# Two column-copied tiles of h rows in each chunk of a graph attention kernel, in place of one in every second chunk

## The diff under test

From chunk 5 on both tiles of group 12 of each chunk (in the last chunk one) come by column copies, so GpSimd gathers 30 tiles of a full chunk in place of 32 and 31 in turn. A chunk then has eight batches of 32 copies, two chunks ahead: six on ScalarE, behind its exponentials, and two on VectorE, one behind each half of the sums that it adds. `cols` has four buffers in use in place of two. GpSimd's two waits a chunk from 5 on are gone, and what is left is the wait for a free quarter of the buffer. `add_cols` moves behind `make_near`, and TensorE's `bond_scores` from ahead of the probabilities to behind the sums.

```diff
-LEAD = 5
...
 COL_G = 12
-COL_FIRST, COL_STEP = 7, 2
-COL_BUFS = 2
+COL_FIRST = 5
+COL_BUFS = 4
 COL_BATCH = 32
-COL_PART = P // COL_BATCH // COL_STEP
-assert COL_PART * COL_STEP * COL_BATCH == P and COL_G % 2 == 0
+COL_BATCHES = (6, 2)
+COL_ROUND = sum(COL_BATCHES)
 
 
 def col_tiles(c):
 
-    return [(0, COL_G)] if c >= COL_FIRST and (c - COL_FIRST) % COL_STEP == 0 and c < NCH - 1 else []
+    if c < COL_FIRST:
+        return []
+    return [(j, COL_G) for j in range(1 if c == NCH - 1 else EPP)]
...
             def keep_step(c, at):
 
-                if c >= LEAD:
-                    keep_step_late(c, at)
-                elif c == RAW + 2:
+                if c == RAW + 2:
...
-            def keep_step_late(c, at):
-
-                last = c == NCH - 1
-                if at == 1:
-                    pool.wait_ge(sums_made, 2 * (c - 1))
-                elif at == (13 if last else 17):
-                    pool.wait_ge(p_turned, c - (c == LEAD or last))
-                elif last and at == 22:
-                    pool.wait_ge(sums_made, 2 * c)
...
             def load_cols(c):
 
-                n, part = divmod(c - COL_FIRST + 1 + COL_STEP, COL_STEP)
...
-                cc = COL_CHUNKS[n]
-                for r0 in range(part * COL_PART * COL_BATCH, (part + 1) * COL_PART * COL_BATCH, COL_BATCH):
-                    for i, r in enumerate(col_regs(cc, r0, r0 + COL_BATCH, ENG.Activation), r0):
+                b0 = COL_ROUND * (c - COL_FIRST + 2)
+                for cc, j, r0 in col_batches[b0:b0 + COL_BATCHES[0]]:
+                    n = cols_upto(cc - 1) + j
+                    if n >= COL_BUFS:
+                        act.wait_ge(cols_added, n - COL_BUFS + 1)
+                    for i, r in enumerate(col_regs(cc, j * P + r0, j * P + r0 + COL_BATCH, ENG.Activation), r0):
                         copied = nc.scalar.activation(view(cols[0:HALF, n % COL_BUFS, 0, i:i + 1], [[P, H]]),
                                                       view(acc[CP:P, 0, bass.ds(r, 1)], [[NACC, H]]), ACT.Copy)
                     copied.then_inc(cols_ok, 1)
...
                     turn(c + 1, 1)
-                    bond_scores(c + 1)
                 pe.wait_ge(open_exp, c + 1)
...
                 if c + 1 < NCH:
-                    if c + 1 < RAW:
-                        bond_scores(c + 1)
+                    bond_scores(c + 1)
                     near_scores(c + 1)
...
             def add_cols(c):
 
-                j, g = col_tiles(c)[0]
-                n = COL_CHUNKS.index(c)
-                dve.wait_ge(bt_in[c % 2], 16 * (c // 2 + 1))
-                dve.wait_ge(cols_ok, (n + 1) * P // COL_BATCH)
-                step(v.tensor_copy(cols[HALF:F, n % COL_BUFS, 0, :], cols[0:HALF, n % COL_BUFS, 1, :]))
-                at = bt[c % 2][0:F, g // 2, j * P:(j + 1) * P]
-                v.tensor_tensor(at, at, cols[0:F, n % COL_BUFS, 0, :], ALU.add).then_inc(cols_added, 1)
+                if col_tiles(c):
+                    dve.wait_ge(bt_in[c % 2], 16 * (c // 2 + 1))
+                    dve.wait_ge(cols_ok, col_batches_upto(c)[0])
+                    dve.wait_ge(cols_dve_ok, col_batches_upto(c)[1])
+                for j, g in col_tiles(c):
+                    n = (cols_upto(c - 1) + j) % COL_BUFS
+                    step(v.tensor_copy(cols[HALF:F, n, 0, :], cols[0:HALF, n, 1, :]))
+                    at = bt[c % 2][0:F, g // 2, j * P:(j + 1) * P]
+                    v.tensor_tensor(at, at, cols[0:F, n, 0, :], ALU.add).then_inc(cols_added, 1)
+
+            def load_cols(c, i):
+
+                if c == COL_FIRST - 2:
+                    dve.wait_ge(cols_table_in, 32)
+                b0 = COL_ROUND * (c - COL_FIRST + 2) + COL_BATCHES[0] + i
+                for cc, j, r0 in col_batches[b0:b0 + 1]:
+                    n = cols_upto(cc - 1) + j
+                    if n >= COL_BUFS:
+                        dve.wait_ge(cols_added, n - COL_BUFS + 1)
+                    for i, r in enumerate(col_regs(cc, j * P + r0, j * P + r0 + COL_BATCH, ENG.DVE), r0):
+                        copied = v.tensor_copy(view(cols[0:HALF, n % COL_BUFS, 0, i:i + 1], [[P, H]]),
+                                               view(acc[CP:P, 0, bass.ds(r, 1)], [[NACC, H]]))
+                    copied.then_inc(cols_dve_ok, 1)
...
-                    if c + 1 < NCH and col_tiles(c + 1):
-                        add_cols(c + 1)
                     if c >= RAW:
                         make_e(c, NQ - 1)
...
                 if c + 1 < NCH:
                     make_near(c + 1)
+                    add_cols(c + 1)
...
                             added.then_inc(sums_added, 1)
+                    if i < COL_BATCHES[1] and COL_FIRST - 2 <= c < NCH - 2:
+                        load_cols(c, i)
                     if g1 == 8 and RAW <= c + 1 < NCH:
                         make_e(c + 1, 2 if c + 1 < NCH - 1 else 1)
```

More of the change, by code:

```diff
@@ L57, with cols_upto, col_batches_upto @@
 COL_G = 12
-COL_FIRST, COL_STEP = 7, 2
-COL_BUFS = 2
+COL_FIRST = 5
+COL_BUFS = 4
 COL_BATCH = 32
-COL_PART = P // COL_BATCH // COL_STEP
-assert COL_PART * COL_STEP * COL_BATCH == P and COL_G % 2 == 0
+COL_BATCHES = (6, 2)
+COL_ROUND = sum(COL_BATCHES)
 def col_tiles(c):
-    return [(0, COL_G)] if c >= COL_FIRST and (c - COL_FIRST) % COL_STEP == 0 and c < NCH - 1 else []
-COL_CHUNKS = [c for c in range(NCH) if col_tiles(c)]
+    if c < COL_FIRST:
+        return []
+    return [(j, COL_G) for j in range(1 if c == NCH - 1 else EPP)]
+def cols_upto(c):
+    return sum(len(col_tiles(i)) for i in range(c + 1))
+def col_batches_upto(c):
+    n = cols_upto(c) * P // COL_BATCH
+    return n - n // COL_ROUND * COL_BATCHES[1], n // COL_ROUND * COL_BATCHES[1]
 def row_tiles(c):
@@ L157, in gnn_kernel @@
         row_tile = sb("row_tile", [P, ROW_BUFS, FH])
-        cols = sb("cols", [P, 4, H, P])
+        cols = sb("cols", [P, COL_BUFS, H, P])
         raw_mv = sb("raw_mv", [P, 2, EPP, CG])
@@ L321, in gnn_kernel @@
         cols_ok = sem("cols_ok")
+        cols_dve_ok = sem("cols_dve_ok")
         cols_added = sem("cols_added")
@@ L449, in far_regs @@
                 skip_runtime_bounds_check_because="src and dst hold numbers of nodes")[1]
+        col_batches = [(c, j, r0) for c in range(NCH) for j, g in col_tiles(c) for r0 in range(0, P, COL_BATCH)]
+        assert len(col_batches) <= COL_ROUND * (NCH - COL_FIRST)
         def col_regs(c, o0, o1, which):
@@ L845, in chunk @@
                         z_keep_halves(b)
-                load_cols(c)
+                if COL_FIRST - 2 <= c < NCH - 2:
+                    load_cols(c)
             def root_table():
@@ L959, in bond_scores @@
                 if col_tiles(c):
-                    pe.wait_ge(cols_added, COL_CHUNKS.index(c) + 1)
+                    pe.wait_ge(cols_added, cols_upto(c))
                 for i in range(CG // 2):
```

## The computation

```python
h = relu(layernorm(x))
h_edge = ((h[src] + edge_attr) @ W).reshape(-1, 2, 64)
el = einsum('ehd,hd->eh', h_edge, attn_l)
er = einsum('nhd,hd->nh', (h @ W).reshape(-1, 2, 64), attn_r)
s = leaky_relu(el + er[dst], 0.2)
ex = exp(s - segment_max(s, dst)[dst])
alpha = ex / segment_sum(ex, dst)[dst]
ft = segment_sum(h_edge * alpha[..., None], dst).mean(heads)
out = x + relu(batchnorm(ft))
```

## Baseline

| | us |
|---|---|
| median of 3 runs (2382.82 to 2395.15) | 2392.62 |
| the profiled execution: its own time | 2385.23 |
| its span in the trace | 2383.5 |
| GpSimd busy | 1465.0 (61%) |
| VectorE busy | 1143.3 (48%) |
| TensorE matmuls busy | 1067.3 (45%) |
| ScalarE busy | 489.5 (21%) |
| in the chain that ended last: "issue" | 46% of the span |
| in the chain that ended last: TensorE | 21% of the span |

### One profiled run, no edit

The page is one execution under the profiler, slowest core; times in us unless marked ns, Lnnn a source line. Parts: engine busy times, 40 slices in busy tenths (PEclk is TensorE's granted clock), DMA queues, the critical chain, the costliest instruction groups (busy, mean ns, idle before and its releaser), DMA issues.

```text
span 2383.5 us, 25091 instructions
## 1 busy us (share of the span) xinstructions
PE 1067.3 (45%) x6252; PEld 744.7 (31%) x6252; DVE 1143.3 (48%) x3283; ACT 489.5 (21%) x2927; POOL 1465.0 (61%) x1558
## 2 busy tenths in 40 slices
PE   1526444443444453444344443444444444435436
PEld 1414333332323232333223232323332333323325
DVE  5766544443444354445434443544454445434437
ACT  2320121122122212211221222122112212221102
POOL 6666556666666666666666666666666666666650
PEclk9857766766676666667666766776676667666657
DMA  6532212222222222222222222222222222222125
GB/s 186 145 80 77 74 47 53 75 50 51 71 56 50 50 78 50 52 49 78 50 51 57 71 50 51 76 51 50 50 78 50 51 50 78 50 51 72 29 58 135
DMA packets 72959, 156.70 MB, mean 66 GB/s; under 512 B 28756, under 2 KB 33376, under 8 KB 66160
## 3 DMA queue, kind: packets, MB, share of 16 engines
q0 software_dynamic: 49536, 52.31, 13.1%
q1 hardware_dynamic: 22162, 99.02, 12.4%
q10 hardware_dynamic: 1112, 3.73, 0.6%
HBM read 143.71 MB, written 9.80 MB: 64 GB/s over the span
## 4 chain that ended last, share of the span: by engine, by line
issue 46%; PE 21%; DVE 11%; another core or an unknown queue 7%; ACTq 6%; ACT 4%; SPq 1%; DVEq 0%; DMA 0%
PE po L1053 9%; ACTq L825 5%; PE p_s L962 4%; ACT cols L825 4%; PE p_s L982 3%; PE pt L952 2%; ACTq L453 1%; DVE acc L1534 1%; DVE onehot L1324 1%; DVE work L1183 1%; PE p_q L902 1%; SPq L564 1%; DVE ohT_i L1330 0%; DVE p_r L1452 0%
## 5 line engine op out<-in xcount | busy, mean ns | idle before, releaser
L681 POOL DMA_INDIRECT work<-h_tab,srcI x1477 | 1395.3, 945 | 839.7 <-issue 423.7
L1053 PE MATMUL po<-scaled,work 128*65 128x64 f32 x3104 | 378.9, 295 | 986.9 <-issue 983.3
L1053 PEld LDWEIGHTS po<-scaled,work 128*65 128x65 f32 x3104 | 340.9, 210 | 1027.9 <-issue 1026.6
L825 ACT ACTIVATE cols<-acc 32x2 f32 x2688 | 375.7, 202 | 810.6 <-issue 809.1
L1534 DVE TENSOR_TENSOR acc<-acc,po 65x64 f32 x776 | 168.6, 217 | 654.3 <-remote 624.6
L1506 DVE TENSOR_TENSOR scaled<-onehot,p_m 128x2048 f32<-128x2048 f32 x48 | 109.8, 2287 | 359.6 <-remote 358.2
L962 PE MATMUL p_s<-work,wpair 128*32 128x256 f32 x784 | 233.2, 464 | 51.5 <-DVE p_r L1452 26.5
L838 ACT ACTIVATE fexp<-fdif 1x2 f32<-1x2 f32 x49 | 9.9, 203 | 829.2 <-issue 670.6
L982 PE MATMUL p_s<-ohT_i,er_st 128*32 128x256 f32 x392 | 157.7, 571 | 11.0 <-DVE er_st L1332 6.4
L962 PEld LDWEIGHTS p_s<-work,wpair 128*32 128x32 f32 x784 | 99.6, 133 | 175.3 <-issue 96.1
L952 PE MATMUL pt<-ident,work 128*128 128x128 f32 x784 | 138.1, 317 | 27.1 <-DVE work L1183 16.3
(11 more groups left out here) (214 smaller groups left out, 975.5 us busy)
## 6 DMA issues: line engine op xcount, KB each, us to landing
work<-in_ea_t SPq DMA_DIRECT2D x49, 1024.0 KB
ohT_i<-in_dst_n SPq DMA_DIRECT2D x49, 512.0 KB
work<-h_tab,srcI POOLq DMA_INDIRECT x1477
acc<-hT_tab SPq DMA_DIRECT2D x2, 1562.5 KB
h_tab<-acc SPq DMA_DIRECT2D x1, 2887.5 KB
work<-in_x SPq DMA_DIRECT2D x1, 2800.0 KB
out<-work SPq DMA_DIRECT2D x5, 448.0 KB
acc<-in_x ACTq DMA_DIRECT2D x3, 672.0 KB
```

The costliest lines, as they stand in the source:

```text
L681: pool.indirect_dma_start(out=row, out_offset=None, in_=x if c < RAW else h_tab, in_offset=bass.IndirectOffsetOnAxis(ap=srcI[:, c, j, g:g ...
L825: copied = nc.scalar.activation(view(cols[0:HALF, n % COL_BUFS, 0, i:i + 1], [[P, H]]), view(acc[CP:P, 0, bass.ds(r, 1)], [[NACC, H]]), AC ...
L1053: m = mm(bank[0:F1, w0:w0 + H * WIN], edge[c % 2][:, j, g, :], scaled[:, j * CG + g, :, :].rearrange("p h w -> p (h w)"), start=(j == 0), ...
```

## Timing with the edit

Slower: a run takes 16.9% more time than it did.

The changed kernel took 2796.25 us, the median of 10 runs (2789.21 to 2810.51), against 2394.07 us of 10 runs of the kernel before (2381.45 to 2404.18): 1.169 times as long, with a 95% interval of 1.165 to 1.172. The profiled execution spans 2791.2 us.

What follows compares the result with a forecast made beforehand. The prediction took ScalarE's six batches, slowed by gathers to 48 us, with VectorE's second batch partly on the path, as the bound: 48.4 us a chunk, 2 more than now, +86 us over 43 chunks, so 2480 us, range 2300 to 2760.

Steps and rivals of the forecast that it cites:

- Gathers slow the other engines' instructions, and pauses let them catch up: While GpSimd gathers, ScalarE's copies come 1.2 us apart; during GpSimd's pauses they run close together.
- A chunk takes 46.4 us now: From chunk 5 on in the kernel before, the time from one chunk's first gather behind its sums wait to the next's.
- Six batches on ScalarE are 33.6 us undisturbed, and would just fit: Per chunk on ScalarE: each batch 1.9 us of register loads and 3.7 us of copies, fitting if nothing were slow.
- Some 12 of the 192 copies would be slow, so 48 us a chunk and 2480 us: ScalarE's copies in a chunk: some 12 at 1.2 us each bring its six batches from 33.6 to 48 us.
- The change removes both paced waits, 8.2 us a chunk: GpSimd's two waits between gathers, 8.2 us a chunk in the kernel before, go with the change.
- VectorE's second batch lies partly on the path, 7 us: Between the last sums and the next chunk's edges, VectorE's 32 copies at 0.217 us take 7 us, partly on the path.
- The other side: four short pauses, 44 us a chunk and 2290 us: Rival: GpSimd's four short buffer waits let others proceed, chunk follows gathers to 44 us; faster by over 0.5%, chance 0.36.

## Afterwards

### Why the prediction was right in its direction and too small

The main cause of the 402 us is that the change puts 192 column copies a chunk on ScalarE, each of two instructions, beside gathers that slow every step from one instruction to the next. With ScalarE's copies alone left out the changed kernel took 2556 us, 241 us less; with VectorE's left out as well it took 2567 us. With the gathers left out instead, 32 copies ran in 3.51 us throughout and the kernel took 1950 us. The other 173 us stand without any copy: GpSimd's gathers, no longer held by two waits a chunk, come in longer bursts, and these slow TensorE. The waits put back in the kernel without copies brought 2242 us, below the kernel before; TensorE's bond scores and VectorE's add of the columns put back to their old places there brought 92 us. The two parts do not add up, since with the copies in place the same waits cost 304 us more (3100 us). So the copies are worth 229 us without the waits and 858 us with them.

*Gathers slow the other engines' instructions, and pauses let them catch up.* Right, and the reason for the direction. In the changed kernel a register operation of 0.046 us took 0.70 us beside gathers.

*A chunk takes 46.4 us now.* That was one of the shorter chunks; 41 of them took 47.2 us on average.

*Six batches on ScalarE are 33.6 us undisturbed, and would just fit.* Right: without gathers they took 32.8 us.

*Some 12 of the 192 copies would be slow, so 48 us a chunk and 2480 us.* This is the step that failed, by its size. The changed kernel has 33 slow copies a chunk. They and two register loads among them take 29 us, some 21 more than the 7.6 that they take undisturbed, where the forecast added 14.4. That is about 7 of the 7.4 us by which a chunk of 55.8 us exceeds the forecast 48.4. Over 41 chunks the 7.4 us make some 300 us of the 316 between 2480 and 2796. A count of 12 had no row behind it, and the rows of the kernel before gave more. In its chunk from 1223.4 us 19 of 64 copies were slow, three singly and then 16 in 15 us, behind 31 that had run fast:

```profile
1239.71 0.31 ACT L825 ACTIVATE cols<-acc 32x2 f32 x2 [0.47 <-issue]
...
1254.62 0.20 ACT L825 ACTIVATE cols<-acc 32x2 f32 x1 [0.50 <-issue]
```

*The change removes both paced waits, 8.2 us a chunk.* The prediction said that pauses let the others catch up, and yet gave the loss of these two no price; that is a second step that failed. Where gathers first ran without them, 51 came in a row, and 102.8 us passed between two of ScalarE's exponentials that lie 22.7 us apart in the kernel before (70.1 us with the waits put back). In the kernel without copies the waits were worth 325 us: with them gathers come in bursts of 16 and 14, without them 24 in a row. Between such bursts TensorE's instructions and its signals catch up; within one a signal of its sums came up to 18 us behind the matmul. In the change itself the sign is the other way, as the 304 us show. The timeline shows GpSimd then gathering just while VectorE copied and standing idle for 22 us a chunk later; that this is the reason was not tried by itself.

*VectorE's second batch lies partly on the path, 7 us.* TensorE waits 12.6 us a chunk for the edges behind it, but ScalarE is as late: without VectorE's copies the kernel took 2762 us, only 34 us less, and TensorE's wait for ScalarE grew from 7 to 19 us.

*The other side: four short pauses, 44 us a chunk and 2290 us.* It did not come. GpSimd's pauses became 13, 3.6 and 2.6 us a chunk, and a chunk without any copies but with these free-running gathers took 51.2 us. The one kernel with 30 gathers a chunk that beat the kernel before, at 43.0 us a chunk, has the waits and no copies. It also lacks the 64 copies a chunk of the kernel before, so what the fewer gathers gave of its gain is not shown.

What is shown is that gathers slow the other engines, and that the copies' instructions and the missing pauses made it cost more here. By which path gathers do so is not shown.

### What to carry to other kernels

Count instructions, not only busy time, before work goes from a gather to an engine. Here 1.5 gathers a chunk at 1.2 us each were saved, and the 192 more copies that replaced them were 384 instructions, of which ScalarE ran one every 0.7 us in the slow stretches. Where one engine's traffic slows the others in stretches, count from the trace how many of the instructions fall into them and how long a stretch lasts, and price the added ones by that rate. A wait for another engine's signal that ends with such a stretch can be a part of the same loss. A wait that looks like lost time on the engine that waits can be what the others live on, and whether it helps depends on what they do in the pause, so try it again after each change of the load.

### What the runs showed of the hardware

TensorE, ScalarE and VectorE slow down together beside a burst of gathers: in the changed kernel between 1204 and 1217 us TensorE's matmuls, its weight loads and ScalarE's copies came at multiples of about 0.70 us, and with the waits put back VectorE's copies had 1.21 us before them. In the chunk of the changed kernel shown above the slow stretch began some 5 us after the burst and ended 3 us after its last gather. Behind the first burst of 51 gathers it ended 8 us after the last one. Without column copies TensorE slowed 8 us after a burst of 24 had begun, and ran fast again 3.5 us after it.

Signals come late as well. Without gathers the signal of TensorE's sums follows its matmul by 0.02 us; in a slow stretch of the changed kernel it took 15.9 us, and without column copies 18.2 us. Whether the signal alone is late, or the end of the matmul, the trace does not tell.

The profile's page counts instructions as DMA traffic of queues of their own. Of one queue here is the changed kernel's row (packets, MB, share of the DMA engines), and behind it that of the kernel without copies; the other's is the same in both:

```profile
q14 instruction: 235, 1.93, 0.2%
```

```profile
q14 instruction: 61, 0.50, 0.1%
```

Packets and MB grow with the program: (1.93 - 0.50) MB over (42368 - 20096) instructions is 64 bytes for one. It would be near at hand that these packets wait behind those of the gathers, but the trace speaks against it. In the slow stretch without column copies, from 1223.4 to 1248.1 us, all packets are the gathers':

```profile
DMA packets 576, 0.61 MB, mean 25 GB/s; under 512 B 288, under 2 KB 288, under 8 KB 576
q0 software_dynamic: 576, 0.61, 15.3%
```

The stretch ended with no packet of instructions in it; one had started at 1218.3 and the next started at 1259.9 us. In the changed kernel's stretch from 1257 to 1273.5 us there is none either.

The Trainium skill's page "Runtime: NRT & Kernel Launch", section "Instruction fetch mechanics", says that the sequencer refills its instructions in blocks over a DMA queue of its own, and that this is mostly hidden. Both agree with these rows: the packets of the queue above are 1.93 MB / 235 = 8.2 KB each, and no slow stretch is seen to end with one. The Trainium skill's page "DMA: Bandwidth & Descriptors", section "Queues, rings and completion order", says that each DMA engine serves its queues in turn, a packet at a time; no run here shows it.
